# Mixing products of a recurrence: a contraction over 32 rows in place of 128 or 64 padded ones

## What was changed

Each product reads only the 32 rows that belong to it, of the weights and of the mixed data. Data, layout, banks, order and semaphores stay as they are.

```diff
                 for g in kinds_of(pair, u):
-                    rows = slice(0, P if g < 4 else D)
+                    rows = slice(32 * (g % 4), 32 * (g % 4) + 32)
                     done = nc.tensor.matmul(mixed_bank(g), b.xB[rows, g, :], b.mix[rows, u % 2, g // 4, :],
                                             start=True, stop=True)
```

## The computation

```python
dx = x_last - x
xm = x + dx * x_miu
mix = jnp.tanh(xm @ x_A).reshape(Bn, Tn, 6, 32)
miu = lambdas + jnp.einsum('btgk,gkc->gbtc', mix, x_B)   # six products over k = 32
xd = x[None] + dx[None] * miu
r_in, w_in, k_in, v_in, a_in, g_in = xd
```

## Baseline

| | |
|---|---|
| time, median of 3 | 594.05 us (593.67 to 594.57) |
| span of the profiled execution, slowest core | 592.4 us (its own launch time is not recorded beside it) |
| spans of the eight cores | 586.3 to 592.4 us |
| TensorE matmul busy (PE) | 464.5 us, 78% |
| weight loads (PEld) | 331.7 us, 56% |
| VectorE (DVE) / ScalarE (ACT) / GpSimd (POOL) | 403.3 / 297.1 / 289.6 us |
| line L1131, the mixing products | 44 matmul records, median 379 ns, starts 266.6 to 300.3 us |
| line L1131, its weight loads | 44 records, median 188 ns |
| waits of VectorE (L612) for L1131 | 11.8 us in 10 |

### One profiled run, no edit

One profiled execution on the slowest core, in us unless ns is written; L12 is line 12 of the kernel. 1 busy time (PEld: TensorE's weight loads), 2 busy tenths in 40 slices (PEclk: granted clock), 3 DMA queues, 4 the chain that ended last, 5 costly groups with the idle time before them and its releaser, 6 DMA issues. The chain is left out here.

```text
span 592.4 us, 14538 instructions; the slowest of 8 cores (586.3 to 592.4 us)
## 1 busy us (share of the span) xinstructions
PE 464.5 (78%) x5648; PEld 331.7 (56%) x5648; DVE 403.3 (68%) x1079; ACT 297.1 (50%) x909; POOL 289.6 (49%) x385
## 2 busy tenths in 40 slices
PE   2744578999988998989996578899435789857986
PEld 1544235778755766865652366676312466634775
DVE  3444479896889888587537778773645875579754
ACT  0420136897828888522353356454002587346971
POOL 2802466865466687324344847310425483257731
PEclk9957577999998999999997789798656898998999
DMA  7920001101001111000000000000000011000200
GB/s 225 280 76 1 0 19 37 37 20 28 1 19 24 32 36 30 1 2 0 2 0 2 3 4 4 4 4 4 1 0 0 19 39 28 0 1 19 48 18 22
DMA packets 11108, 16.12 MB, mean 27 GB/s; under 512 B 2336, under 2 KB 6304, under 8 KB 10912
## 3 DMA queue, kind: packets, MB, share of 16 engines
q1 hardware_dynamic: 11040, 15.20, 9.8%
HBM read 8.57 MB, written 0.33 MB: 15 GB/s over the span
## 5 line engine op out<-in xcount | busy, mean ns | idle before, releaser
L989 PE MATMUL bank<-wqkv,hT 128*128 128x512 f32 x104 | 66.3, 771 | 25.9 <-DVE rot_s L486 21.9
L761 ACT ACTIVATE probs<-logits,neg_max 128x128 f32<-128x128 f32 x208 | 81.0, 395 | 2.6 <-DVE neg_max L441 2.6
L292 POOL TENSOR_TENSOR probs<-probs,sums 128x512 f32<-128x512 f32 x52 | 54.0, 1040 | 28.7 <-DVE sums L453 28.5
L721 ACT ACTIVATE sq<-bank 128x1024 f32<-128x1024 f32 x26 | 26.6, 1024 | 81.6 <-PE bank L989 81.3
L309 POOL TENSOR_TENSOR rot_c<-rot_c,rot_s 128x1024 f32<-128x1024 f32 x26 | 61.3, 2360 | 0.0
L315 POOL TENSOR_TENSOR rot_c<-rot_c,rnorm 128x1024 f32<-128x1024 f32 x26 | 49.5, 1902 | 7.8 <-ACT rnorm L745 5.7
L989 PEld LDWEIGHTS bank<-wqkv,hT 128*128 128x128 f32 x104 | 22.1, 236 | 50.5 <-issue 46.5
L1096 PE MATMUL bank<-hnT,w 128*128 128x256 f32 (+1 forms) x168 | 40.6, 381 | 5.2 <-DVE rot_s L486 3.8
L436 DVE TENSOR_TENSOR logits<-bank,mask 128x512 f32<-128x512 f32 x52 | 35.2, 677 | 10.1 <-PE bank L1080 10.0
L761 ACT ACTIVATION_READ_ACCUMULATOR probs<-logits,neg_max 128x1 f32 x208 | 40.0, 192 | 0.0
L441 DVE TENSOR_REDUCE neg_max<-logits 128x4 f32<-128x512 f32 x52 | 35.7, 686 | 1.8
(11 more groups left out here) (293 smaller groups left out, 1163.5 us busy)
## 6 DMA issues: line engine op xcount, KB each, us to landing
v<-v SPq DMA_DIRECT2D x48, 128.0 KB, 2.3
wqkv<-in_wqkv_dram SPq DMA_DIRECT2D x1, 1536.0 KB, 14.1
rope_raw<-in_rope_dram SPq DMA_DIRECT2D x1, 1024.0 KB, 8.8
w<-in_w_dram SPq DMA_DIRECT2D x1, 682.0 KB, 13.7
a_x<-in_x_own_dram SPq DMA_DIRECT2D x2, 256.0 KB, 4.3
x_res<-in_x_ring_dram SPq DMA_DIRECT2D x1, 512.0 KB, 9.9
wo<-in_wo_dram SPq DMA_DIRECT2D x1, 512.0 KB, 15.6
a_weights<-in_a_w_dram SPq DMA_DIRECT2D x1, 448.0 KB, 5.0
```

Of the source, the lines that this page charges most:

```text
L292: nc.gpsimd.tensor_tensor(f.probs[:, g % 4, heads], f.probs[:, g % 4, heads], f.sums[:, g % 4, 1, heads].unsqueeze(2).to_broadcast([P, H / ...
L761: last = nc.scalar.activation(f.probs[:, g % 4, h, :], f.logits[:, g % 2, h, :], ACT.Exp, bias=f.neg_max[:, g % 4, h:h + 1], accum_out=f.s ...
L989: last = nc.tensor.matmul(mem.bank12[:, a * 512:(a + 1) * 512], f.hT[:, c0:c0 + P], mem.wqkv[:, s.layer(g), a * 512:(a + 1) * 512], start= ...
```

## A guess before measuring

TensorE, busy 15.00 of 15.00 us, was taken to set the pace; 4.3 us from overlap against 1.4 to 1.8 us for changes of form left about 2.6 net, so 594.05 - 2.5 = 591.6 us, range 590.6 to 593.6.

## Measured

Change in run time: +1.9%.

The kernel became slower: 605.01 us (median of 4, 604.51 to 606.37) against 594.11 us in the same series, ratio 1.0187 with a 95% interval of 1.0137 to 1.0238: a loss clear of the noise, of about 2%. The forecast was 591.6 us.

What follows compares the result with a forecast made beforehand.

Steps and rivals of the forecast that it cites:

- The clock is 1.00 where the change acts: Where the change acts, TensorE sets the pace, busy 15.00 of 15.00 us at a clock of 1.00, VectorE 9.03.
- no overlap: Rival: 32-row products on different row groups do not overlap; only nine borders remain, 1.8 us, giving 595.8; slower had chance 0.06.
- The two products of a call run side by side: In calls with two mixing products, different row groups and banks let both overlap: 0.43 us less in ten calls, 4.3 us.
- Nine new changes of form at about 0.20 us each: In TensorE's order, nine new borders between product forms cost 1.4 to 1.8 us, two of them costing little early on.
- The gain reaches the end, since the later engines follow TensorE: VectorE gets input 0.4 us earlier, ScalarE's and GpSimd's last stage steps follow TensorE, so the gain is kept: 591.6 us.

## Looking back

### Why the prediction was wrong

**The main cause.** The change made the first call with two mixing products 0.43 us shorter, in a stretch where TensorE was already thinly used, and TensorE's clock then fell from 2.4 to 1.2 GHz for 23.9 or 27.3 us of the input stage, on 20 of 32 cores in four launches (six seen in the trace, the others counted by spans over 598 us). A core that fell took 51.0 to 52.4 us for the input stage, one that did not 40.3, the kernel before 42.7. The slowest core of the trace lost 8.3 us in the input stage and 5.0 us in the recurrence behind it, and its span grew from 592.4 to 604.6 us. The time is that of the slowest core, so one fallen core is enough. With the first of the four units alone left at its padded rows, none of 80 cores fell and the kernel took 594.91 us beside 592.02 for the kernel before; with the first unit alone on 32 rows, 18 of 32 fell. With everything on 32 rows and only that one call issued twice, so that it streams for as long as before, 3 of 24 fell, on another chip; with all calls of two products issued twice, on the chip of the first two, 5 of 24. So the missing 0.43 us carries most of the fall. It is not all of it: in the three kernels that gave the time back but kept narrower rows there, 11 of 72 cores fell, against none where the unit was padded. Whether that rest comes from the rows or from the changes of form was not separated. Nor is it known what picks the cores: all eight had the same 1.63 us of work in 3.00 there, and two of them kept their clock.

**"The clock is 1.00 where the change acts."** This is the step that failed. The 1.00 was read from 275 to 290 us of the kernel before, where TensorE is full, and kept in the sum for the kernel after, as if the change could not touch it. The fall began at 265.5 to 270.6 us, ahead of that stretch. The windows of the kernel before show TensorE at 2.06 us of 3.00 there, two waits for VectorE in it; the change took 0.43 us out of it, and the clock of 1.00 became 0.50. No rival in the forecast had the clock in it, and the strongest one named, no overlap, was the wrong one.

The Trainium skill, in TensorE: Matmul & The Clock Gate, Part 1, says that the default state is the throttled one and that activity releases it. That the clock fell after 1.63 us of work in 3.00, where it had stayed up after 2.06, agrees, though two cores with the same 1.63 us kept it. What the section says of sustained work bringing the clock back does not agree here: TensorE is shown busy for 5.00 of 5.00 us in window after window at 0.50, until 294.5 us. The measurement decides.

**"The two products of a call run side by side."** Right. A call took 0.64 us to the next start instead of 0.97 on a core with full clock. Part 3 of the Trainium skill's TensorE: Matmul & The Clock Gate says that products at different tile positions run concurrently in the array, and these 0.64 us agree. The table in its section Why this matters for your kernels says that a single product of 32 rows takes as long as one of 128; the timeline agrees, with 0.69 us for the two records of the first, lone mixing product on 32 rows and 0.70 us on 128.

**"Nine new changes of form at about 0.20 us each."** Right in size: call and following product together saved 0.23 us, as 0.43 less one change would give, and the whole stage 42.7 - 40.3 = 2.4 us where 2.6 was forecast. The first of the four units had no part in it: with it left padded the stage took the same 40.2 to 40.3 us, and with it alone on 32 rows a core that did not fall took the same 42.7. There the next product waits for VectorE, 0.36 us before and 0.79 after. So the 0.43 us that went with the fall of the clock bought no time at all.

**"The gain reaches the end, since the later engines follow TensorE."** Wrong, also apart from the fall. With 2.4 us less in the input stage and no fall, the recurrence behind it took 96.7 us on the mean instead of 92.3, at half clock for 42.2 us instead of 25.6. Its code is untouched. In the traces it goes with the length of the input stage: of the twelve cores in two traces that came out of it after 42.7 us, every one took 90.9 to 93.9 us for the recurrence; of the 32 traced cores that came out after 40.0 to 40.3 us or after 44.1 us in five kernels, one took 91.7 us and the others 93.6 to 98.0. With the first unit padded and 2.2 us of dead products put near the end of the input stage, seven of eight cores were back at 90.8 to 93.7 in the trace, though the median over ten launches, 597.37 us beside 594.62 for the kernel before on that chip, did not follow. That the recurrence's clock depends on how it lies in time fits the traces, but is not shown.

### What to carry to other kernels

Before work is taken off TensorE, look for the thinnest microseconds that the change touches, not only at the stage's average: a saving of 0.43 us beside two waits, worth nothing in itself, cost each core that fell 10.7 to 12.1 us of the input stage here, and leaving one unit of four padded removed the fall, though not the longer recurrence (594.91 us beside 592.02). Padding rows with zeros was what kept the clock up here, so a "wasted" product is to be priced at the clock that the work behind it would have without it. In a program on eight cores, look at every core's span and clock: core 2 of the trace after alone, 586.9 us where it had 589.0, would have told of a success.

### What the runs showed of the hardware that was not expected

- A low stretch in the input stage lasted 23.9 us on most fallen cores and 27.3 us on the rest, with TensorE busy throughout; with padded products behind the first unit it was 23.9 us as well. The stretches of 23.9 us began 4.2 to 4.3 us after the core's first mixing product, those of 27.3 us 2.5 to 2.6 us after it; both traced falls with the one call issued twice are of the second kind. What ended them was not found.
- Whether a core falls is not fixed by the program: the same kernel gave 6, 6, 4 and 4 fallen cores in four launches, and different ones each time.
- Two products of the same form on different row halves overlap also when they are of different stages: with every mixing product on 64 rows, the product ahead of a call (L1209) and the call took 1.06 us together, against 0.63 and 0.97 when the forms differed.
- The recurrence, the same instructions in each kernel, took between 90.8 and 98.0 us on the traced cores, with 20.0 to 46.5 us of it at half clock.
